# A transformer layer on eight cores: moved ramp work, split statistics, and attention values in one row of passes

**Profiler page.** One profiled execution on the slowest core, in us unless ns is written; L12 is line 12 of the kernel. 1 busy time (PEld: TensorE's weight loads), 2 busy tenths in 40 slices (PEclk: granted clock), 3 DMA queues, 4 the chain that ended last, 5 costly groups with the idle time before them and its releaser, 6 DMA issues.

```text
span 240.7 us, 4833 instructions; the slowest of 8 cores (238.2 to 240.7 us)
## 1 busy us (share of the span) xinstructions
PE 230.4 (96%) x1728; PEld 196.1 (81%) x1728; DVE 176.9 (74%) x446; ACT 166.1 (69%) x336; POOL 76.3 (32%) x138
## 2 busy tenths in 40 slices
PE   6799899999999999899999899999999999999995
PEld 6577688586686668667988479999999999999994
DVE  2668699576696537767987988988787888878642
ACT  3446599576694444587564228979999999999761
POOL 6384499968689520046235000000000000000000
PEclk9889999999999999999999999999999999999999
DMA  5569994427700069940000005362536271000001
GB/s 108 188 117 197 247 304 166 157 47 230 198 2 3 0 231 313 316 191 0 4 0 0 0 0 188 165 256 97 207 144 253 98 295 57 0 1 3 0 3 44
DMA packets 9559, 29.07 MB, mean 121 GB/s; under 512 B 3976, under 2 KB 5648, under 8 KB 8512
## 3 DMA queue, kind: packets, MB, share of 16 engines
q1 hardware_dynamic: 9264, 28.43, 36.8%
q10 hardware_dynamic: 272, 0.33, 0.7%
HBM read 28.43 MB, written 0.33 MB: 120 GB/s over the span
## 4 chain that ended last, share of the span: by engine, by line
PE 84%; DVE 6%; issue 3%; DMA 2%; ACT 2%; POOL 1%; ACTq 1%; DVEq 0%; POOLq 0%
PE ps L1475 19%; PE ps L1490 18%; PE ps L527 12%; PE ps L502 6%; PE ps L541 5%; PE ps L446 3%; DMA biased<-in_onehot 2%; PE ps L1455 2%; PE ps L569 2%; PE ps L1412 2%; PE ps L560 1%; PE ps L458 1%; PE ps L489 1%; PE ps L1331 1%; PE ps L1265 1%
## 5 line engine op out<-in xcount | busy, mean ns | idle before, releaser
L1475 PE MATMUL ps<-x_half,w_half 128*128 128x256 f32 x384 | 56.4, 282 | 0.5 <-ACT x_half L1227 0.5
L669 DVE CUSTOM_DVE_ANT_0 biased<-ps,strip 128x512 f32<-128x512 f32 x64 | 41.7, 688 | 16.6 <-PE ps L502 15.1
L1475 PEld LDWEIGHTS ps<-x_half,w_half 128*128 128x128 f32 x384 | 50.2, 189 | 0.7 <-ACT x_half L1227 0.7
L1490 PE MATMUL ps<-w_half,h_hi 128*128 128x256 f32 x256 | 48.3, 282 | 0.0
L300 POOL TENSOR_SCALAR biased<-biased,row_max 128x512 f32<-128x512 f32 x64 | 43.4, 694 | 15.5 <-DVE row_max L669 15.2
L351 ACT ACTIVATE probs<-ps 128x1024 f32<-128x1024 f32 x32 | 32.3, 1022 | 18.4 <-PE ps L527 18.0
L1597 DVE TENSOR_TENSOR w_half<-w_raw,w_half 128x512 fp32r<-128x512 f32 x64 | 44.0, 689 | 0.9
L1748 DVE TENSOR_TENSOR h_lo<-ctxT,h_hi 128x256 fp32r<-128x256 f32 x64 | 27.2, 425 | 18.6 <-ACT h_hi L1240 17.6
L1490 PEld LDWEIGHTS ps<-w_half,h_hi 128*128 128x128 f32 x256 | 39.5, 190 | 0.6 <-issue 0.3
L527 PEld LDWEIGHTS ps<-flip,biased 128*128 128x128 f32 x256 | 29.5, 141 | 9.4 <-POOL biased L300 5.3
L1237 ACT ACTIVATE ctxT<-ps,bias 128x256 f32<-128x256 f32 x64 | 30.4, 476 | 9.0 <-PE ps L1475 5.6
(11 more groups left out here) (237 smaller groups left out, 310.0 us busy)
## 6 DMA issues: line engine op xcount, KB each, us to landing
w_raw<-in_w_exp SPq DMA_DIRECT2D x8, 2048.0 KB, 9.8
strip<-scratch_bias SPq DMA_DIRECT2D x16, 448.0 KB, 5.7
w_ffn<-in_w_ffn SPq DMA_DIRECT2D x1, 768.0 KB, 5.8
w_qkv<-in_w_qkv_t SPq DMA_DIRECT2D x1, 512.0 KB, 6.8
ctxT<-in_ctx_cols SPq DMA_DIRECT2D x1, 512.0 KB, 5.3
lin_v<-in_ctx_in SPq DMA_DIRECT2D x4, 128.0 KB, 3.6
x_in<-in_x SPq DMA_DIRECT2D x3, 128.0 KB, 3.3
w_key<-in_w_key SPq DMA_DIRECT2D x1, 257.0 KB
```

What stands on the lines that cost most here:

```text
L669: dve.tensor_tensor_reduce(out=biased[:, step % RING, :], in0=ps[:, SCORE_BANKS[step % len(SCORE_BANKS)], :], in1=strip[:, h % STRIPS, at: ...
L1475: mm = pe.matmul(ps[:, n % ZR, 0:OWN], w_half[:, e % 2, wh, 0, c * HID + k * P:c * HID + (k + 1) * P], x_half[:, xh, c, :], start=(i == 0 ...
L1490: mm = pe.matmul(ps[:, 4 + 2 * (e % 2) + i, 0:CH], rhs[:, n % HR, i * P:(i + 1) * P], w_half[:, e % 2, wh, 1, k * CH:(k + 1) * CH], start= ...
```

**Starting point.**

| what | before |
|---|---|
| time, median of 3 runs | 243.8 us (242.43 to 244.21) |
| time of the profiled execution, and its span on the slowest core | 242.46 us, 240.7 us |
| spans of the eight cores | 238.2 to 240.7 us |
| PE busy | 230.4 us, 96% |
| PE weight loads busy | 196.1 us, 81% |
| DVE busy | 176.9 us, 74% |
| ACT busy | 166.1 us, 69% |
| POOL busy | 76.3 us, 32% |
| PEclk in slices 1 to 4 of 40, in tenths | 9 8 8 9 |
| chain that ended last, by engine | PE 84%, DVE 6%, issue 3%, DMA 2%, ACT 2% |
| chain, L527, L502 and L541 | 12%, 6% and 5% of the span |

**Task.**

```python
x = x + attn(layernorm(x))            # 16 heads of 16, bias by bucket of the distance
x = x + xattn(layernorm(x), ctx, ctx) # 4 heads of 64, gates, decayed sums, rms norm
x = x + ffn(layernorm(x))             # attention over 256 channels, then 8 experts:
#   hmid = relu(x @ W1[e] + b1); eout = hmid @ W2[e] + b2; y = sum(gates * eout)

# attn:
scores = einsum('bhqd,bhkd->bhqk', q, k) * scale + compute_bias(N, N, table)
out = einsum('bhqk,bhkd->bhqd', softmax(scores), v)
out = out.transpose(0, 2, 1, 3).reshape(B, N, C) @ w_proj.T + b_proj
```

**Modification.** Each group's values are multiplied in one row at one step. In the ramp, units 2 and 3 are scored before the last stacks and values are done, some PSUM banks change, the second context gates move one step, and the two DMA groups swap. Three small matmuls are added ahead of the bias lines. In the last group one projection matmul moves behind the values. In the mixing stage the statistics of the second layer norm are taken in two halves of columns, the half of the rows that ScalarE picks for the query input is exchanged with VectorE's, and the second half's transposes stand behind the first tile's value products. In the feed-forward stage some of VectorE's splits of the expert weights move.

```diff
@@ orders of the steps and banks
-        av_step = {first + GROUP * TT * g + AV_AT + 2 * k: (g, k) for g in range(LAST) for k in range(0, TT, 2)}
+        av_step = {first + GROUP * TT * g + AV_AT: g for g in range(LAST)}
-        CONTEXT_STEP = 6
+        CONTEXT_STEP = 7
-        VALUE_BANKS = (5, 6)
-        STACK_BANKS = ((0, 1, 2, 7), (0, 1, 2, 7), (2, 7, 3, 4), (2, 7, 3, 4))
+        VALUE_BANK = 6
+        STACK_BANKS = ((0, 1, 2, 7), (0, 1, 2, 7), (3, 5, 4, 7), (3, 5, 4, 7))
@@ sync
             sp.wait_ge(wv_loaded, 16)
+            s.load_first(sp)
             for to, of in ((w_proj[:], ...), (b_row[:], b_proj)):
                 sp.dma_start(to, of).then_inc(setup_loads, 16)
-            s.load_first(sp)
@@ scalar, at_step
-                    if t % 2 == 0 and h + 4 < HEADS:
+                    if two == 0:
+                        set_apart(1, 1)
+                    elif two == 1:
+                        set_apart(2, 0)
+                    elif t % 2 == 0 and h + 4 < HEADS:
                         set_apart(h // 2 + 2, t // 2)
...
             set_apart(1, 0)
-            set_apart(1, 1)
@@ tensor, v_products
-                    pe.wait_ge(lo_done, VALUE_BANKS[t // 2] - QK_BANKS[0] + 1)
+                    pe.wait_ge(lo_done, VALUE_BANK - QK_BANKS[0] + 1)
+                if t == 2:
+                    pe.wait_ge(v_done, 1)
@@ tensor, at_step
-                if 2 <= step < UNITS and step % 2 == 0:
-                    if step == 2:
-                        pe.wait_ge(stack_act, 8)
-                        pe.wait_ge(stack_dve, 8)
-                    if step + 1 >= len(SCORE_BANKS):
-                        pe.wait_ge(s.maxed, step + 2 - len(SCORE_BANKS))
+                if 4 <= step < UNITS and step % 2 == 0:
+                    pe.wait_ge(s.maxed, step + 2 - len(SCORE_BANKS))
                     scores(step)
                     scores(step + 1)
-                    if step == 2:
-                        context_gates((2, 3), s.CONTEXT_BANK)
...
+                if step == 5:
+                    pe.wait_ge(stack_dve, 8)
+                    context_gates((2, 3), s.CONTEXT_BANK)
                 if step in av_step:
-                    g, k = av_step[step]
-                    if k == 0:
-                        pe.wait_ge(exped, GROUP * TT // 2 * (g + 1))
...
-                    for kk in range(k, k + 2):
+                    g = av_step[step]
+                    pe.wait_ge(exped, GROUP * TT // 2 * (g + 1))
...
+                    for kk in range(TT):
                         for hh in range(GROUP):
@@ tensor, last_group
-                pe.wait_ge(setup_loads, 16 * 2)
-                pe.wait_ge(attT_done, 1)
-                project(0, 0)
                 pe.wait_ge(exped, UNITS // 2 - 2)
                 pe.wait_ge(att_done, LAST)
                 half_values(0, range(TT))
...
                 half_values(1, range(TT // 2, TT))
+                pe.wait_ge(setup_loads, 16 * 2)
+                pe.wait_ge(attT_done, 1)
+                project(0, 0)
@@ tensor, ramp
             turn_x(range(2))
+            keep_warm(3)
             bias_lines()
...
             scores(0)
             scores(1)
+            scores(2)
             pe.wait_ge(s.zc_done, 1)
             stack_rows(2)
             v_products(0)
             v_products(1)
             stack_rows(3)
+            pe.wait_ge(s.maxed, 1)
+            scores(3)
             v_products(2)
             v_products(3)
@@ vector, ramp
             at_step(1)
-            copy_stacks(3)
-            for step in range(2, END):
+            copy_stacks(3, (1,))
+            at_step(2)
+            at_step(3)
+            copy_stacks(3, (3,))
+            for step in range(4, END):
                 at_step(step)
@@ mixing stage, scalar
-            for half in range(2):
-                copy_columns(1, half)
+            copy_columns(1, 0)
             act.wait_ge(small_loads, 16 * SMALL)
-            act.wait_ge(xT_act, 4)
-            act.wait_ge(xT_dve, 4)
-            act.activation(q_in[:], xnT[:, :, OWN:SEQ], ACT.Copy, scale=half_is[:, 1:2]).then_inc(picked_1, 1)
+            act.wait_ge(xT_act, 3)
+            act.wait_ge(xT_dve, 3)
+            act.activation(q_in[:], xnT[:, :, 0:OWN], ACT.Copy, scale=half_is[:, 0:1]).then_inc(picked_1, 1)
+            copy_columns(1, 1)
@@ mixing stage, tensor
-            turn_rows(1)
+            turn_half(1, 0)
...
-            value_products((0, 1))
+            value_products((0,))
+            turn_half(1, 1)
+            value_products((1,))
             columns_done(1, 1)
@@ mixing stage, vector
+            def first_columns():
+                dve.wait_ge(x3_pool, POOL_STEPS)
+                dve.wait_ge(x3_steps, TT + 1)
+                for t in range(TT):
+                    dve.bn_stats(stats_of_half[:, t, 0, :], x3[:, t, 0:P]).then_inc(half_stats, 1)
+
+            def second_columns(tiles):
+                dve.wait_ge(x3_pool, POOL_STEPS * len(POOL_HEADS))
+                for t in tiles:
+                    dve.wait_ge(x3_steps, TT + 1 + t + 2)
+                    dve.bn_stats(stats_of_half[:, t, 1, :], x3[:, t, P:CH]).then_inc(half_stats, 1)
+                for t in tiles:
+                    dve.wait_ge(half_stats, TT + t + 1)
+                    dve.bn_aggr(mv[:, t, :], stats_of_half[:, t].rearrange("p a n -> p (a n)")).then_inc(ln_mv, 1)
...
-            head_output(3)
-            row_statistics(1, x3)
+            first_columns()
+            for pair in (range(2), range(2, TT)):
+                head_output(3, pair)
+                second_columns(pair)
             normalise(1, x3)
@@ feed-forward stage, vector
-            split_low(0, 0)
...
             dve.wait_ge(s_max, 2)
+            split_low(0, 0)
             for i in range(OT):
-                split_low(0, i + 1)
+                if i > 0:
+                    split_low(0, 1)
                 dve.wait_ge(s_ps, i + 1)
...
+            split_low(0, 2)
             split_low(0, 3)
```

More of the change, by code:

```diff
@@ L381, in copy_values @@
                 act.activation(values[:, 2 * i:2 * i + 2, :, 0:HD],
-                               ps[:, VALUE_BANKS[i], :].rearrange("p (t h d) -> p t h d", t=2, h=HEADS), ACT.Copy) \
+                               ps[:, VALUE_BANK, :].rearrange("p (t h d) -> p t h d", t=2, h=HEADS), ACT.Copy) \
                     .then_inc(v_done, 1)
@@ L450, in v_products @@
             def v_products(t):
-                if t % 2 == 0:
-                    pe.wait_ge(lo_done, VALUE_BANKS[t // 2] - QK_BANKS[0] + 1)
+                if t == 0:
+                    pe.wait_ge(lo_done, VALUE_BANK - QK_BANKS[0] + 1)
+                if t == 2:
+                    pe.wait_ge(v_done, 1)
                 if t == 0:
@@ L457, in v_products @@
                     for c in range(CT):
-                        mm = pe.matmul(ps[:, VALUE_BANKS[t // 2], (t % 2) * CH:(t % 2 + 1) * CH],
+                        mm = pe.matmul(ps[:, VALUE_BANK, (t % 2) * CH:(t % 2 + 1) * CH],
                                        xT_half[xh][:, c, t * P:(t + 1) * P], qkv_half[wh][:, c, 2 * CH:3 * CH],
@@ L520, in at_step @@
                     pe.wait_ge(shifted, u + 1)
+                    if u == 0:
+                        pe.wait_ge(stack_act, 8)
                     if u == 2:
+                        pe.wait_ge(stack_dve, 7)
                         pe.wait_ge(v_done, 2)
@@ L529, in at_step @@
                     mm.then_inc(turned, 1)
+                if step == 5:
+                    pe.wait_ge(stack_dve, 8)
+                    context_gates((2, 3), s.CONTEXT_BANK)
                 if step in av_step:
-                    g, k = av_step[step]
-                    if k == 0:
-                        pe.wait_ge(exped, GROUP * TT // 2 * (g + 1))
[L534 to L537, removed]
-                    for kk in range(k, k + 2):
+                    g = av_step[step]
+                    pe.wait_ge(exped, GROUP * TT // 2 * (g + 1))
+                    if g == 0:
+                        pe.wait_ge(s.zc_done, 3)
+                    if g >= 1:
+                        pe.wait_ge(att_done, g)
+                    for kk in range(TT):
                         for hh in range(GROUP):
@@ L542, in at_step @@
                                            probs[:, h % PROB_HEADS, kk, :], start=(kk == 0), stop=(kk == TT - 1))
-                    if k == TT - 2:
-                        mm.then_inc(s.av_done, 1)
+                    mm.then_inc(s.av_done, 1)
                 if step in ot_step:
@@ L736, in context_part, with copy_stacks @@
                                   s.gate_row[:].unsqueeze(1).to_broadcast([P, len(tiles), GATES]), ALU.add).then_inc(s.zc_done, 1)
-            def copy_stacks(b):
-                for j in (1, 3):
+            def copy_stacks(b, blocks=(1, 3)):
+                for j in blocks:
                     dve.wait_ge(stack_ps, 4 * b + j + 1)
@@ L863, in load_first @@
         _, ctx_cols, gate_w, _ = self.inputs
```

(35 more changed lines are left out.)

**After the run.** Change in run time: -0.85%.

| what | before | after |
|---|---|---|
| time, median of 21 runs each | 244.21 us | 241.82 us |
| ratio, with its 95% interval | 1 | 0.9915 (0.9887 to 0.9943) |
| time of the profiled execution, span of its slowest core | 242.46, 240.7 us | 241.99, 240.3 us |
| spans of the eight cores | 238.2 to 240.7 us | 236.3 to 240.3 us |
| cores per run with a mean granted clock of 0.987 or less | 1.96 | 0.06 |

The ratio says 2.1 us less of 244.21 us (0.85%). Runs in the chip's slower state, and by the same rule those over 1.5% above the fastest, are left out of the ratios and of the last row; of the changed kernel that drops two runs near 272 us, and two of 244.82 and 244.95 us in each of which one core had a mean clock of 0.986, with which the last row would read 0.16.

The account below looks back on a forecast made before the run. The prediction took the slowest core's time, which follows TensorE for most of the span, as the bound. Its terms, -0.45 - 0.3 - 0.3 - 0.2 + 0.2, summed to -1.05 us: 242.7 us, range 240.8 to 244.2.

Parts of the forecast that it names:

- The sum: Whole kernel: -0.45 - 0.3 - 0.3 - 0.2 + 0.2 = -1.05 us, so 242.7 us, within 1% of before (chance 0.70).
- the part behind the loop's start: Attention loop to experts: row of 32 -0.45 us, last group -0.2 us, second stage +0.2 us.
- the ramp's part: Ramp ahead of the loop: earlier scores -0.3 us and clock warm-up by small matmuls -0.3 us.
- Two rows made one: Attention loop's values: one row of 32 pays the 0.15 us in and out once, for three groups: -0.45 us.
- Earlier scores: Ramp: two scores move ahead; fourth pair of scores from 30.14 us to about 29.85 us: -0.3 us.
- premise that the change leaves the strip alone: Ramp: the second unit waits for its strip until 25.03 us, which the change doesn't touch.
- Small matmuls: Warm-up: three more small matmuls may lift the granted clock of 8 tenths in slices 2 and 3: -0.3 us.
- Last group: Last group of the attention loop: it loses a wait of TensorE for a copy: -0.2 us.
- Mixing stage: Second stage: later transposes delay query input some 0.5 us; split statistics and earlier pick return about 0.3 us: +0.2 us.
- The rival: Ramp: clock drop gone, earlier scores fill all idle, about 1 us more each: near 240.6 us; over 1% faster, chance 0.24.

**Why the prediction was right in its range, and in which steps it was not.**

**The main cause.** The kernel takes 0.85% less time (ratio 0.9915). Of the 2.1 us, 1.0 us comes between the loop's start and the experts, on every core, and 0.82 us of that is the row of 32 passes. The rest comes from the ramp, or most of it, and there the main cause is the earlier place of the third and fourth unit's scores. With these scores put back to their old place, together with their banks, copies and context gates, and everything else as changed, the kernel took 244.96 us instead of 241.82 us, and its ratio to the kernel before was 1.0022 (0.9989 to 1.0055): no gain is left. Those 2.6 us by the ratios are more than the whole gain, because the other two edits of the ramp, the three small matmuls and the order of the loads, cost 2.5 us under the old order (ratio 1.0102, 1.0051 to 1.0154, with these two alone).

The place matters because the second bias strip lands late on some cores in every profiled execution here. In the old order TensorE then waits in one piece, up to 3.66 us in these runs, its granted clock goes to half (1.2 GHz, not 2.4) from about 27 us on, for some 10 us on the slowest cores, and the core reaches the loop up to 3.5 us later. In the new order the wait is cut in two pieces by a score and the value products, 1.38 and 1.42 us on the slowest core, and the clock stays up there. Over the 64 cores of the eight profiled executions (both kernels and six in between) the clock fell in that place on all 13 cores that waited for 1.90 us or more in one piece, and on none of the 51 others. The Trainium skill, page "TensorE: Matmul & The Clock Gate", section "What's actually happening", says that the clock depends on how busy the engine has been recently; the traces agree: 1.00 while it was busy, 0.50 after the wait of 2.97 us.

What is argued and not shown is how often this fall struck the kernel before: its one profiled execution had falls from 9 to 15 us alone, and the other runs have only a mean clock per core, which does not tell the two places apart (1.96 cores per run at 0.987 or less before, 0.06 in the changed kernel). With the row of 32 alone, and so with the ramp of before, one core of eight did fall from 27 to 33 us.

**The sum.** It was -1.05 us, the measured change -2.1 us by the ratio. 242.7 us was forecast, 241.82 us measured, within the range. That is in part luck: the range, 240.8 to 244.2 us, held everything from no gain to twice the forecast, the part behind the loop's start was put at -0.45 us and was -1.0 us, and the ramp's part, put at -0.6 us and in fact some -1.1 us, came by another way. By its terms:

- *Two rows made one, -0.45 us: right mechanism, too small.* The prediction saved only the 0.15 us of going in and out. Measured: 0.82 us, with the row alone changed (loop start to last group 54.36 us instead of 55.18 us). The sixteen further passes are cheaper than the first: one row of 32 is 3.57 us in the chain, two of 16 were 3.70 us, and one way in and out of 0.15 us falls away.
- *Earlier scores, -0.3 us by counting TensorE's work between unit and loop: the step that failed.* It gives 0.67 us where a strip is late, nothing where it isn't, and its real worth was not in work moved but in the clock, 1.5 to 3.5 us on the cores that would have lost it. The prediction read one core of one execution, where the wait was 1.07 us and the clock held. The three times before, 242.43 to 244.21 us, hinted at something that one profile doesn't show. Its premise that the change leaves the strip alone did not hold either: the second unit started at 26.61 us on the slowest core of the changed kernel, and at 25.03 us before.
- *Small matmuls, -0.3 us by the clock between 6 and 18 us: not found.* Alone they gave 1.0027 (0.9986 to 1.0068), and without them the changed kernel took 241.57 us. The clock from 9 to 15 us did rise (1.00 on all cores of the changed kernel, a fall on five of eight before), but on the cores whose strip is late TensorE spends what it gains waiting for it. Together with the loads' new order, under the old order of scores, they made the kernel 1.0% slower.
- *Last group, -0.2 us for a wait of TensorE: not found, there was no such wait.* In the profile of before the two matmuls of that projection start at 86.06 us with no idle of TensorE ahead of them, and take 0.53 us. Moving them behind the values only moves that time: from the loop's start to the mixing stage's first gate products the slowest cores took 63.52 us before and 62.86 us after, 0.66 us less, and the row of 32 alone gives 0.82 us.
- *Mixing stage, +0.2 us: wrong sign, -0.3 us.* The later transposes did cost the query input 0.44 us, as forecast at some 0.5 us (2.69 us from the first value product to the query product became 3.13 us). But by the timeline the split statistics gave 0.49 us ahead of it (from the first gate products to the first value product 31.64 us instead of 32.13 us), and from the query product to the experts it is 13.69 us instead of 13.96 us. The row maximum there starts 4.51 us behind the query product instead of 4.92 us, with one split of weights less ahead of it; that this makes the 0.27 us was read from the timeline, and none of the edits of this stage was tried alone. The prediction had 0.3 us for the statistics and the pick together, and did not count the splits.

**The rival.** The prediction's strongest way to a larger gain, the clock's fall gone and the idle of the ramp filled, is near to what happened, though by another fall than the one that it looked at. The fall at 9 to 15 us is gone, but without the small matmuls, and with that fall back on five of eight cores, the time was no longer by the ratio. The one that decided starts at about 27 us, and the profiled execution of before did not have it. The gain ended at 0.85%, short of the 1% of this rival.

**What stays open.** The new order of scores was not tried alone on the kernel before, so that its worth without the small matmuls and the new order of loads is not measured. Nor was the order of loads put back in the changed kernel: it made the kernel before 0.54% slower alone, and whether the late strips of the changed kernel (issued at 17.93 us on the slowest core, 16.89 us at the latest before) come from it is not shown. The profiled executions point that way: the latest issue of the first strip was 16.89 to 17.18 us in the three with the old order of loads, and 17.20 to 17.93 us in the five with the new one. If it holds, the order of loads put back might make the changed kernel faster still. Why one core's strips come late and another's do not is not known either.

**What to carry to other kernels.**

Where an engine waits for a transfer whose landing varies, cut the wait in pieces with work that doesn't depend on it: here the same work in another order was worth 2.6 us of 244 us by the ratios (1.0022 and 0.9915), mostly by TensorE's clock. Speeding up what runs into such a wait can cost time: two edits that looked harmless and brought TensorE there a microsecond earlier made the kernel 2.5 us slower, though one of them, the order of the loads, may have made the strips later too. And before pricing a ramp, look at the clock and the starts of the stages on all cores and at the spread of all runs, not at one core of one profile; a difference that is the same on eight cores (the row's 0.82 us) can then be told from one that depends on the run.

**What the runs showed of the hardware.**

- A longer row of passes is a little cheaper than two short ones. 16 passes of values, four heads side by side, took 1.85 us in the chain and 32 took 3.57 us, so the second sixteen cost 1.72 us.
- At half the clock the eight context gates took 1.97 us instead of 1.10 us, and one fall from about 27 to 37 us cost a core up to 3.5 us (from the second unit to the loop 9.9 us instead of 6.4 us).
- With all eight cores at work the granted clock was 1.00 from 160 to 200 us, with TensorE busy for all 40 us, in the profiled execution of the changed kernel.
- Two cores of one program, the kernel before with the small matmuls and the new order of loads, started the loop at 28.42 and 36.10 us, 7.7 us apart by strips and clock.
- The strips of one program land further apart than TensorE's work: in the changed kernel the first scores started at 18.93 to 19.97 us on all cores, and the second unit, which needs a strip, between 22.20 and 26.61 us.
